# First mixture begun inside the first attention, heads-of-16 values on column tiles, and an early first x in a six-stage fp32 decoder kernel

**Profiler page.** How to read it: one execution, slowest core, us unless ns; L and a number is a source line. 1 busy time by engine, 2 the same in 40 slices (tenths; PEclk the granted TensorE clock), 3 DMA queues, 4 the chain that set the end, 5 groups by cost and what they waited for, 6 DMA issues and landing times.

```text
span 1691.9 us, 28465 instructions
## 1 busy us (share of the span) xinstructions
PE 1599.5 (95%) x11048; PEld 1435.1 (85%) x11048; DVE 1012.5 (60%) x2176; ACT 677.7 (40%) x1777; POOL 181.5 (11%) x174
## 2 busy tenths in 40 slices
PE   6999999799999999899998699999998899999997
PEld 5888888689898989788887599999998798989896
DVE  6776777564545445766655466667774554444446
ACT  1554454422222222123332366656664344444443
POOL 1222232210000000020000231111110000000001
PEclk9999999989999999989999799989988799999999
DMA  5000100011011101000001855667660000000001
GB/s 200 2 14 1 39 2 1 1 61 38 24 38 36 37 24 37 19 20 13 31 1 15 114 70 68 81 74 115 80 88 14 13 26 26 25 26 12 25 12 50
DMA packets 43064, 66.50 MB, mean 39 GB/s; under 512 B 4560, under 2 KB 33488, under 8 KB 42832
## 3 DMA queue, kind: packets, MB, share of 16 engines
q1 hardware_dynamic: 42960, 65.09, 19.7%
HBM read 36.24 MB, written 2.10 MB: 23 GB/s over the span
## 4 chain that ended last, share of the span: by engine, by line
PE 85%; DVE 8%; issue 2%; ACT 2%; DMA 1%; SPq 1%; POOL 0%; DVEq 0%; POOLq 0%; ACTq 0%
PE ps L83 22%; PE ps L84 21%; PE ps L85 21%; PE ps L1538 6%; PE ps L1525 3%; PE ps L350 2%; PE ps L374 2%; PE ps L1515 2%; PE ps L361 2%; PE ps L344 1%; PE ps L1512 1%; DVE X L863 1%; DVE negm L1716 1%; DMA nQs<-nQc_h 1%; SPq L1373 1%
## 5 line engine op out<-in xcount | busy, mean ns | idle before, releaser
L825 DVE TENSOR_TENSOR m6hT_l<-m6h,m6hT_h 128x512 fp32r<-128x512 f32 x128 | 88.4, 692 | 188.1 <-ACT m6hT_h L729 188.0
L731 ACT ACTIVATE m2hT_h<-ps 128x512 fp32r<-128x512 f32 x128 | 76.7, 599 | 282.1 <-PE ps L85 282.1
L827 DVE SCALAR_TENSOR_TENSOR m2hT_l<-ps,m2hT_h 128x512 fp32r<-128x512 f32 x128 | 88.5, 691 | 157.4 <-ACT m2hT_h L731 157.4
L728 ACT ACTIVATE m6h<-ps,m6b 128x512 f32<-128x512 f32 x128 | 88.3, 690 | 218.8 <-PE ps L85 204.2
L1624 ACT ACTIVATE nPr<-ps,negm 128x128 f32<-128x128 f32 x512 | 146.2, 371 | 67.3 <-DVE negm L1716 67.0
L1716 DVE TENSOR_REDUCE negm<-ps 128x4 f32<-128x512 f32 x128 | 88.1, 688 | 101.4 <-PE ps L1515 101.2
L83 PE MATMUL ps<-w_h,m6hT_h 128*128 128x256 f32 x512 | 145.0, 283 | 2.6 <-DVE X L863 2.0
L85 PE MATMUL ps<-w_h,m6hT_l 128*128 128x256 f32 x512 | 145.8, 285 | 0.0
L1538 PEld LDWEIGHTS ps<-nV,nPT 128*128 128x128 f32 x1024 | 130.9, 200 | 16.9 <-issue 14.9
L84 PE MATMUL ps<-w_l,m6hT_h 128*128 128x256 f32 x512 | 145.1, 283 | 0.0
L85 PE MATMUL ps<-m2w_h,m2hT_l 128*128 128x256 f32 x512 | 144.9, 283 | 0.0
(11 more groups left out here) (270 smaller groups left out, 4297.5 us busy)
## 6 DMA issues: line engine op xcount, KB each, us to landing
nKm<-nKc_h SPq DMA_DIRECT2D x64, 128.0 KB, 4.6
nQs<-nQc_h SPq DMA_DIRECT2D x64, 128.0 KB, 6.6
raw<-in_w_e1i SPq DMA_DIRECT2D x9, 512.0 KB, 3.2
raw<-in_w_e1o SPq DMA_DIRECT2D x9, 512.0 KB, 3.2
raw<-in_w_e6i SPq DMA_DIRECT2D x9, 512.0 KB, 3.4
raw<-in_w_e6o SPq DMA_DIRECT2D x9, 512.0 KB, 3.3
raw<-in_w_a SPq DMA_DIRECT2D x8, 512.0 KB, 4.5
nKm<-nKc_l SPq DMA_DIRECT2D x32, 128.0 KB, 5.3
```

What stands on the lines that cost most here:

```text
L728: nc.scalar.activation(c.h32[:, u % 2, :], ps[:, u % 2, :], ACT.Gelu, bias=bias)
L731: nc.scalar.activation(c.hT[0][:, ch, :], ps[:, u % 2, :], ACT.Relu).then_inc(c.s["hi_ready"], 1)
L825: last = nc.vector.tensor_tensor(c.hT[1][:, ch, :], c.h32[:, u % 2, :], c.hT[0][:, ch, :].bitcast(F32), ALU.subtract)
L827: last = nc.vector.scalar_tensor_tensor(c.hT[1][:, ch, :], ps[:, u % 2, :], 0.0, c.hT[0][:, ch, :].bitcast(F32), ALU.max, ALU.subtract)
```

**Timings so far.**

| what | value |
|---|---|
| time before, median of 3 | 1692.24 us (1685.35 to 1699.0) |
| the profiled execution's own time | 1693.69 us |
| its span in the trace | 1691.9 us |
| PE busy | 1599.5 us (95%) |
| PE weight loads busy | 1435.1 us (85%) |
| DVE busy | 1012.5 us (60%) |
| ACT busy | 677.7 us (40%) |
| share of the chain that ended last | PE 85%, DVE 8%, issue 2%, ACT 2%, DMA 1% |

**Computes.**

```python
x = LN(x + attn16x64(x))        # stage w: causal, 16 heads of 64
x = LN(x + mixture8(x, ctx))    # stage m2: 8 experts 256->512->256, relu, gates from ctx and itok
x = LN(x + routed_ffn(x))       # stage f3: 2 shared + top 2 of 16 routed experts, silu
x = LN(x + band_attn16x16(x))   # stage n, first half: 16 heads of 16, band of +-8 tokens
x = LN(x + cross_attn16x16(x, ctx_512))  # stage n, second half: 16 heads of 16, keys from ctx
x = LN(x + mixture8_gelu(x))    # stage m6: 8 experts 256->512->256, gelu
```

**Change tried.** Three places are changed. (a) During steps 28 to 35 of the wide attention each engine also does m2's first weight splits, its first six transposes of x, and its first four `up` steps; tiles are placed anew so that these do not overlap live ones, and m2's first order begins with `down` 0 and 1, as m6's did. (b) In the narrow attention the values of a head take V (17 columns) as the stationary operand and the transposed P (128 columns) as the moving one, four heads going to four column tiles at rows 0, 32, 64 and 96 of a bank; ACT copies the bank out once per sequence, PE transposes it back (four transposes), and DVE normalises from there. The steps behind it (normalise, transpose z, output projection, norm) come one step later, and the back transposes take turns with the projections in their two banks. (c) The first group's x of the narrow attention is transposed and split at the end of f3's last group, into f3's own tiles, and the first layout DMAs are issued as soon as each channel half is there, first sequences first.

```diff
+    W_X_AT, W_U_AT, W_W_AT = 28, NP, (28, 30)
+    def w_following(p):
+        return ([("w", W_W_AT.index(p))] if p in W_W_AT else []) + \
+            ([("x", p - W_X_AT)] if 0 <= p - W_X_AT < M_EARLY_X else []) + ([("u", p - W_U_AT)] if 0 <= p - W_U_AT < M_EARLY else [])
...
-            start = [("w", 0)] + [("x", k) for k in range(4)] + [("w", 1)]
-            start += [("u", 0), ("x", 4), ("x", 5), ("u", 1), ("x", 6), ("x", 7)]
+        start = [("d", 0), ("d", 1)]
...
             for i in range(QH):
-                h = 4 * q + i
-                last = nc.tensor.matmul(ps[:, ZB5, h * ZW:(h + 1) * ZW], N.PT[:, n % 2, i, :], N.V[:, G % 2, b, h, :],
-                                        start=True, stop=True)
+                last = nc.tensor.matmul(ps[ZROWS * i:ZROWS * i + ZW, ZB5, q * S:(q + 1) * S], N.V[:, G % 2, b, 4 * q + i, :],
+                                        N.PT[:, n % 2, i, :], start=True, stop=True)
...
+        def back_z(B):
+            pe.wait_ge(s["zr_ready"], B + 1)
...
+            for q in range(4):
+                last = nc.tensor.transpose(bank[:, q * S:(q + 1) * S], N.zr[:, q, :], ident[:, :])
+            last.then_inc(s["zb_full"], 1)
...
-            step += [(kind, (n - at) // 4) for kind, at in (("zn", 6), ("zt", 7), ("o", 8), ("na", 8), ("ns", 9), ("nb", 10))
+            step += [(kind, (n - at) // 4) for kind, at in (("ze", 6), ("zb", 7), ("zt", 8), ("o", 9), ("na", 9), ("ns", 10), ("nb", 11))
...
+            elif kind == "ze":
+                act.wait_ge(s["z_full"], i + 1)
...
+                nc.scalar.activation(N.zr[:, :, :].rearrange("p a b -> p (a b)"), ps[:, ZB5, :],
+                                     ACT.Identity).then_inc(s["zr_ready"], 1)
...
-            if c == FC and not last:
+            if c == FC and last:
+                order.append(("h", c - 1))
+            if c == FC:
                 order += [("x", k) for k in range(DC)]
...
             if G == 0:
-                lay_keys(0)
+                for x in range(2):
+                    sp.wait_ge(s["g_evac"], n_filled(G, NK + x))
+                    sp.sem_inc(waited_sp, 1)
+                    lay_keys(0, x)
+                for x in range(2):
+                    sp.wait_ge(s["g_evac"], n_filled(G, NQF + x))
+                    sp.sem_inc(waited_sp, 1)
+                    lay_queries(0, x)
                 lay_keys(1)
-                sp.wait_ge(s["g_evac"], n_filled(G, NQF + 1))
-                sp.sem_inc(waited_sp, 1)
-                lay_queries(0)
                 lay_queries(1)
```

More of the change, by code:

```diff
@@ L207, in program, with w_slot @@
     m = r2.again()
+    W.QT, W.KT, W.V = [None, None], [None, None], [None, None]
+    def w_slot(G):
+        W.QT[G] = m.place(f"wQT{G}", [P, 8, WT], F32)
+        at = m.at
+        W.KT[G] = m.place(f"wKT{G}", [P, 8, WT], F32)
+        return at
+    w_slot(0)
     W.XT = pair(m, "wXT", [P, DC, WT])
-    W.QT = m.place("wQT", [P, 2, 8, WT], F32)
-    W.KT = m.place("wKT", [P, 2, 8, WT], F32)
-    W.V = m.place("wV", [P, 2, GW, H, 64], F32)
+    W.V[0] = m.place("wV0", [P, GW, H, 64], F32)
+    m2_hidden_at = w_slot(1)
+    m.at += 8 * KB
+    W.V[1] = m.place("wV1", [P, GW, H, 64], F32)
     W.Pr = m.place("wPr", [P, 3, 2, QH, S], F32)
@@ L280, in w_pool, with w_tensor @@
                                         ALU.pow).then_inc(s["rstd_ready"], 1)
-    def w_tensor(pe):
+    def w_tensor(pe, after):
         s = W.s
@@ L349, in scores @@
                     rows64 = slice(64 * half, 64 * half + 64)
-                    last = nc.tensor.matmul(ps[:, WSB[half], i * S:(i + 1) * S], W.QT[rows64, G % 2, 4 * u + i, tok],
-                                            W.KT[rows64, G % 2, 4 * u + i, tok], start=False, stop=i == QH - 1)
+                    last = nc.tensor.matmul(ps[:, WSB[half], i * S:(i + 1) * S], W.QT[G % 2][rows64, 4 * u + i, tok],
+                                            W.KT[G % 2][rows64, 4 * u + i, tok], start=False, stop=i == QH - 1)
                     if i == QH - 1:
@@ L409, in w_tensor, with w_scalar @@
                 fill(kind, i)
-    def w_scalar(act):
+            for kind, i in w_following(p):
+                if kind == "x":
+                    after["x"](i)
+                elif kind == "u":
+                    after["u"](0, i)
+    def w_scalar(act, after):
         s = W.s
@@ L455, in w_vector_start, with w_vector @@
         v.wait_ge(W.s["bq_ready"], 1)
-    def w_vector(v, link, extra):
+    def w_vector(v, link, extra, c2, after):
         s = W.s
@@ L471, in fill @@
                 if kind == "q":
-                    last = nc.vector.scalar_tensor_tensor(W.QT[:, G % 2, 2 * j:2 * j + 2, :], two, 1 / 8.0,
+                    last = nc.vector.scalar_tensor_tensor(W.QT[G % 2][:, 2 * j:2 * j + 2, :], two, 1 / 8.0,
                                                           W.bq8[:, 2 * j:2 * j + 2].unsqueeze(2).broadcast_to([P, 2, WT]),
@@ L475, in fill @@
                 elif kind == "k":
-                    last = nc.vector.tensor_tensor(W.KT[:, G % 2, 2 * j:2 * j + 2, :], two,
+                    last = nc.vector.tensor_tensor(W.KT[G % 2][:, 2 * j:2 * j + 2, :], two,
                                                    col_bk1[:, 2 * j:2 * j + 2].unsqueeze(2).broadcast_to([P, 2, WT]), ALU.add)
@@ L479, in fill @@
                     b, half = divmod(j, 2)
-                    last = nc.vector.tensor_tensor(W.V[:, G % 2, b, half * 8:(half + 1) * 8, :],
+                    last = nc.vector.tensor_tensor(W.V[G % 2][:, b, half * 8:(half + 1) * 8, :],
                                                    bank.rearrange("p (h e) -> p h e", h=8),
@@ L553, in w_vector @@
                 fill(kind, i)
+            for kind, i in w_following(p):
+                if kind == "w":
+                    split_unit(v, c2.first, i, cut(c2.slot0, i * RAW, RAW), RAW)
+                elif kind == "x":
+                    mix_transposed_x(v, c2, i)
+                else:
+                    after["u"](0, i)
+                    after["w"](0, i)
         for b in range(B):
@@ L582, in mix_setup @@
             c.slots = [pair(m, f"{tag}w{i}", [P, 2 * RAW]) for i in range(2)]
+            c.slot0 = [Region(nc, r1.start + at * KB, 8 * KB).place(f"{tag}w{at}", [P, 2 * RAW], F32R) for at in (8, 40)]
         c.end = m.at
@@ L624, in mix_order @@
     def mix_order(c):
-        if c.gelu:
-            start = [("d", 0), ("d", 1)]
-        else:
-            start = [("w", 0)] + [("x", k) for k in range(4)] + [("w", 1)]
-            start += [("u", 0), ("x", 4), ("x", 5), ("u", 1), ("x", 6), ("x", 7)]
+        start = [("d", 0), ("d", 1)]
         beside = {4: [("l", 0), ("l", 1)], 5: [("l", 2), ("l", 3)], 6: [("g", 0)], 7: [("g", 1), ("e", 0)], 8: [("g", 2)]} if c.gelu else {}
-        for u in range(M_EARLY if c.gelu else 2, NU + 2):
+        for u in range(M_EARLY, NU + 2):
             start += [("u", u)] if u < NU else []
-            if c.gelu and u == M_EARLY:
+            if u == M_EARLY:
                 start += [("x", 6), ("x", 7)]
@@ L644, in mix_order, with mix_x_bank @@
         return start + [("c", 2 * NG - 1)]
+    def mix_x_bank(c, k):
+        return 5 if c.gelu and k < M_EARLY_X else 4 + k % 2
     def mix_tensor_parts(pe, c):
@@ L648, in transposed_x @@
             g, ch = divmod(k, DC)
-            if c.gelu and ch == 0:
-                pe.wait_ge(N.s["x_done"], (NG + g + 1) * GB)
+            if ch == 0:
+                pe.wait_ge(*((N.s["x_done"], (NG + g + 1) * GB) if c.gelu else (W.s["x_done"], (g + 1) * GB)))
+            if k == 0 and not c.gelu:
+                pe.wait_ge(W.s["g_evac"], w_fill(NGW - 1, "v", 3) + 1)
             if c.gelu and k == 0:
                 pe.wait_ge(N.s["g_evac"], n_filled(NGG - 1, NF - 1))
-            pe.wait_ge(c.s["g_evac"], k + 1)
+                pe.wait_ge(N.s["z_ready"], NSEQS - GB)
+            pe.wait_ge(c.s["g_evac"], k + (2 if c.gelu and k < M_EARLY_X else 1))
             for j in range(GB):
-                last = nc.tensor.transpose(ps[:, 4 + k % 2, j * S:(j + 1) * S], X[:, g * GB + j, ch * P:(ch + 1) * P], ident[:, :])
+                last = nc.tensor.transpose(ps[:, mix_x_bank(c, k), j * S:(j + 1) * S], X[:, g * GB + j, ch * P:(ch + 1) * P], ident[:, :])
             last.then_inc(c.s["g_full"], 1)
@@ L661, in logits @@
             for t in range(g * GB, (g + 1) * GB):
-                xh, xl = ([x[:, i, t * S:(t + 1) * S] for i in range(DC)] for x in c.XT)
+                xh, xl = ([x[:, g, i, t % GB * S:(t % GB + 1) * S] for i in range(DC)] for x in c.XT)
                 last = router_products(nc, ps[:, 4, t * 2 * E_OUT:(t + 1) * 2 * E_OUT], xh, xl, gw, E_OUT)
@@ L673, in up @@
                 pe.wait_ge(c.s["g_evac"], (g + 1) * DC + 2)
+            if first and u < 2 and not c.gelu:
+                pe.wait_ge(W.s["p_exp"], 2 * NP - 1 + u)
             if first and u == 0:
@@ L677, in up @@
                 pe.wait_ge(prep_done, i * c.per + (c.pair0 + 2 * e2))
```

(75 more changed lines are left out.)

97 lines of the change are left out of this document (56 added, 41 removed).

**After the run.** Faster: a run takes 1.0% less time than it did.

The changed kernel takes 1670.26 us (median of four runs, 1667.70 to 1671.68) against 1688.80 us for the kernel before in the same comparison: a ratio of 0.9895, 95% interval 0.9854 to 0.9936. It is faster by 18.5 us, or 1%. Runs of the kernel before spread over 22 us (1676.87 to 1699.00), those of the changed one over 4 us.

The account below looks back on a forecast made before the run. PE was taken to bound the kernel, idling and running slowed at the two stage changes. Terms 13 (first mixture entry) + 8 (narrow attention entry) + 16 (values) = 37 us gave 1655 us, range 1630 to 1680.

Parts of the forecast that it names:

- the gain of over 1%: Whole kernel: faster by over 1%, chance 0.80; within 1% 0.17; slower by over 1% 0.03.
- The narrow attention's values: Narrow attention: column tiles save 53 us, back transposes cost 19; net 34 - 10 (ACT) + 8 - 16 = 16 us.
- half a microsecond a sequence, 16 us: Narrow attention: transposing z waits for copy, back transposes and a normalisation queued behind a maximum, costing 16 us.
- 10 us for ACT: Narrow attention: 10 us deducted for ACT's 1.14 us of exponentials a quad, PT copy and extra 512-column copy per sequence.
- the pace of two column tiles: Narrow attention: values taken at the wide attention's pace, 0.55 us for eight instead of 0.96, saving 53 us over 128 quads.
- The strongest rival in the prediction: Longer z chain stalls PE and lowers its clock, DVE's splits delay wide attention's last maxima: 1690 us; within 1% 0.17.
- The way into the first mixture: Wide attention's end: transposes and up steps fill PE's holes; 9 us idle and clock cost could return, counted 13 us.
- delay from the weight splits on DVE: Wide attention's last steps: DVE must do 5 to 6 us of weight splits among the maxima.
- The way into the narrow attention: Entry from the routed stage: x already split and six layouts fewer ahead of the first scores should give 8 us.

**Why the prediction was right, and where its sum was wrong.**

The prediction was 1655 us (1630 to 1680) from a sum of 13 + 8 + 16 = 37 us; the kernel took 1670.3 us, 18.5 us less than before in the same comparison. Direction and range held, the sum was twice too large. That the time lies inside the range is in part luck of its width: one of the three terms failed whole, and the gain of over 1%, held most likely, was met narrowly (ratio 0.9895, with an interval of 0.9854 to 0.9936 that reaches beyond 0.99).

**Main cause of the outcome.** The gain comes from the two stage entries, the way from the wide attention into the first mixture and the way from the routed stage into the narrow attention; the column tiles brought nothing. With the column tiles undone and everything else kept, the kernel took 1669.1 us, against 1670.3 us with them. In both, the first quad (four heads of one sequence of the narrow attention) begins at 927.4 us, 19.5 us earlier than in the trace before. The two entries were not undone one by one; what each brought is read from the traces. The tiles cut PE's busy time in the quads by 45.7 us, and PE's idle time there grew by 43.8 us. Most of that idle, 32.0 us, was PE waiting for the normalised z (18.8) and for the low half of its transpose (13.2), which stood on DVE behind a row maximum that itself waited for PE's scores of that step. Moving only those two operations ahead of the maximum took the kernel to 1644.9 us, and 23.6 us of the idle away. The idle that this order left stands in further waits, of the values for the copied bank and for what the trace calls issue above all.

**The narrow attention's values: counted 16 us, brought about 0.** This is the term that failed. In the prediction's words, transposing z "now waits for copy, back transposes and a normalisation queued behind a maximum, perhaps half a microsecond a sequence, 16 us". The mechanism was the right one and the wait itself was well sized: 19.6 us over the run. But it was only half of the bill. The low half of the transposed z was queued behind the next maximum, 16.5 us more, and the prediction had not counted it. It had stood behind a maximum before the change too, and cost 0.7 us there; with cheaper values in front of it the same place in the order cost 16.5. Nor was the longer drain counted: from the scores of quad 127 to `down` 16 of the last mixture, the kernel took 90.4 us with the tiles and 85.6 without. Waits of the values for the bank copy (5.5 us) and for what the trace calls issue, time for which it shows no reason (9.2 us, against 2.1 before), stand where I had put 10 us for ACT. The saving in matmul work was larger than counted, not smaller. I took the pace of two column tiles, 0.55 us for eight records, and four tiles took 0.41; the values' busy time fell from 131.0 to 52.9 us, and the back transposes cost 20.9 us where I had counted 19. By the Trainium skill, "TensorE: Matmul & The Clock Gate", Part 3, matmuls with few stationary columns run at once when their outputs start at different column tiles, 2.38 times as fast for three. The trace agrees in kind, though its case is not the page's: eight records with 128 moving columns on four column tiles took 0.41 us, where eight transposes with 128 moving columns and no column tiles took 1.10 us in the same kernel.

**The strongest rival in the prediction was this mechanism.** It was stated as z stalling PE "over 1 us in each of the 32 sequences", with the clock falling and the end at 1690 us. The stall was 36.1 us over 31 sequences, so a little over 1 us each, and it did eat the values' saving. What the rival had wrong is the clock: it did not fall, it stayed at 1.00 through both halves of the narrow attention. And the maxima of the wide attention were not delayed by the weight splits.

**The way into the first mixture: counted 13 us, brought 7.** `down` 0 begins 6.8 us earlier, and `down` 2, where both kernels have done the same work, 7.4 us. The prediction had all of PE's 9 us of idle and the cost of the slow clock coming back. The clock did in large part, from 0.82 between the scores of step 31 and `down` 0 to 0.94. The idle time did not: it was 11.2 us of 37.7 there, and 7.4 of 29.4 are left. The two waits ahead of x's transposes (4.9 us) went, but the attention's own waits, 3.4 us for the transposed P and 3.9 for the low half of z, stand in PE's order ahead of the new work, and nothing was put between. The scores of step 31 also came 1.5 us later. The prediction had expected delay from the weight splits on DVE; the trace shows another reason. PE itself now does three groups of x's transposes ahead of these scores, 0.5, 0.8 and 0.5 us up to the next matmul, while DVE's row maxima beside them waited for PE.

**The way into the narrow attention: counted 8 us, brought 10.7**, with 0.9 us more inside the routed stage. The wait of the first scores for the query DMA fell from 8.3 us to 0.5, and the stretch from the last `down` to the first scores from 29.7 to 19.0 us. A wait of 6.7 us for V's copy on DVE, just ahead of the last projections, stayed as it was.

**The clock had a part, of unclear cause.** The cross attention gained 7.5 us while its granted clock rose from 0.88 to 1.00. With the tiles undone it was 0.90 and the same quads took 5.0 us longer than with them, while the quads of the band attention took 3.1 us less. How much of this is clock and how much is work was not separated. The kernel before also varies with its clock from run to run: over seven runs its time fell from 1694.1 to 1678.1 us as its mean granted clock rose from 0.963 to 0.973. With the tiles undone the mean was 0.973 too, and the time 1669.1 us. So at the same mean clock the two kernels, which differ in the two entries, are 9 us apart, and not 21 as their medians are. Part of the other 12 us may be the entries' own doing, since their clock rose (0.82 to 0.94 and 0.76 to 0.82); this was not separated.

**What to carry to other kernels.**

An operation that gets cheaper shortens a kernel only as far as the engines' program orders allow. When a result gains a stage on its way (here copy, back transpose, normalise), go through each engine's program and ask what stands ahead of each new piece, and whether that in turn waits for the engine that will need it. The sign in a trace is a wait of the reader right behind a long idle of the producer, in front of another operation; the cure was two operations moved ahead of the one that waits (1670.3 to 1644.9 us), or the reader one step later with one of the two moved (1645.8 us), and each was worth more than all of the change. An operation that has long stood behind such a wait for free can begin to cost once the work in front of its reader gets cheaper. Count every hop of such a chain, since each queued hop charges its own wait.

**What the runs showed of the hardware that was not expected.**

- Values on four column tiles of 17 columns ran at well over twice the pace of those with the operands the other way round: eight records of 128 moving columns took 0.41 us, where eight of 17 moving columns with 128x128 loads took 0.96 us. The line of the values in the changed kernel against the one before:

```profile
L1603 PE MATMUL ps<-nPT,nV 128*17 128x128 f32 x1024 | 52.9, 278 | 15.6 <-issue 9.2 <-ACT nzr L1722 5.5 <-DVE nPT L1808 0.8
```

```profile
L1538 PE MATMUL ps<-nV,nPT 128*128 128x17 f32 x1024 | 131.0, 261 | 12.2 <-DVE nz L1681 8.2 <-issue 2.1 <-DVE nPT L1721 0.8
```

- Within the quads the clock went against the idle time. In the quads of the two kernels with 17 moving columns PE was busy 95 to 98% of the time, and the granted clock averaged 0.96 and 0.88 (before), 0.98 and 0.90 (tiles undone). In the three kernels with column tiles PE was busy only 80 to 92%, and the clock was at its upper level, 2.4 GHz, throughout (1.00). Five traces agree, but the two kinds also differ in their weight loads (PEld busy 303 us before, 202 after), and no run separated the causes. At the two stage entries it went with the idle time instead: on the way into the narrow attention PE was busy 12.0 of 29.7 us at 0.76 before, and 10.9 of 19.0 us at 0.82 after.
- The kernel before spread over 22 us from run to run in the first comparison and over 16 us in the second, each of the others over no more than 5 us. What varied with it is the granted clock: ordered by time, the seven runs of the kernel before in the experiments are also ordered by their mean clock (1694.1 us at 0.963, 1690.3 at 0.966, 1684.6 at 0.969, 1678.1 at 0.973). What makes one run get more than another is not shown.
